# A graph layer whose gathered table holds projected rows, with a rewritten preparation and closing stage

### What is the reference?

```python
# gnn: mean over the incoming edges, then a product
agg = segment_sum(xn[src], dst); deg = segment_sum(1, dst)
gnn = relu(xn @ W_self + (agg / max(deg, 1)) @ W_neigh + b)
# mixer: linear attention on xn, with a gate that has a layer norm of its own
k = softmax(k, over the nodes); out = q @ (k^T v)
gate = sigmoid(gelu((layernorm(xn) * ln_g + ln_b) @ Wg1 + bg1) @ Wg2 + bg2)
mix = (out * gate) @ Wproj + bproj
x2 = x + gnn + mix
# ffn: graph attention over 131072 other edges gives each node's gates for 4 experts
out = x2 + sum_e gate_e * (gelu(layernorm(x2) @ W1[e] + b1[e]) @ W2[e] + b2[e])
```

### Which lines change?

- `prepare`: the table holds `xn @ W_neigh` in place of `xn`. ScalarE makes the normalized rows (VectorE did). The turned rows stay in SBUF (`xnT`). The second transposes (with a diagonal), the products of K and their maxima are gone. The mixer's norm is a factor per row, `r2`. Buffers are doubled or tripled and loops are unrolled.
- `aggregate`: the products of K and their maxima stand beside the first steps. `xnT` is stored to DRAM by one transfer at its start. The gate's hidden rows are multiplied by the broadcast `r2`. `ln_g` goes into `Wg1`, and `ln_b` into its bias. The sort's first part is spread over 20 blocks of steps where it was over 10. The first parts of `base` are loaded near the end.
- `gnn_out`: no transpose of the mean and no product with `W_neigh`. VectorE scales `acc`, adds `base`, makes `x2` and its moments; ScalarE makes the normalized rows; a group's turned rows are copied in 4 pieces and the heads in one. The stores stand on the SP queue.

The diff, cut to its core:

```diff
@@ prepare
-                    V.tensor_tensor(rstd[:, 1, :], rstd[:, 1, :], std[:, 0, :], ALU.mult)
...
-                    for u in range(GT):
-                        V.tensor_scalar(xn[:, u, :], xg[:, u, :], mv[:, u, 0:1], rstd[:, 0, u:u + 1],
-                                        ALU.subtract, ALU.mult).then_inc(s_xn, 1)
-
-                    for u in range(GT):
-                        V.tensor_scalar(diag[:, u, :], c.ident[:], rstd[:, 1, u:u + 1], None, ALU.mult).then_inc(s_diag, 1)
-                    if behind:
-                        maxima(g - 1, g)
...
+                def table(g):
+
+                    for i, (u0, count) in enumerate(HALF):
+                        pe.wait_ge(s_xnT, g * TURNS + (i + 1) * KC)
+                        for u in range(u0, u0 + count):
+                            n = g * GT + u
+                            if n >= 2:
+                                pe.wait_ge(s_tabs, n - 1)
                             for k in range(KC):
-                                last = nc.tensor.matmul(bankK[2 * i + h][:, 0:HB], wk[:, k, D + h * P:D + (h + 1) * P],
-                                                        xnT[:, k, i * HB:(i + 1) * HB], start=(k == 0), stop=(k == KC - 1))
-                    last.then_inc(s_k, 1)
+                                last = nc.tensor.matmul(psT[n % 2][:, 0:D], xnT[:, k, n * P:(n + 1) * P], wneigh[:, k, :],
+                                                        start=(k == 0), stop=(k == KC - 1))
+                            last.then_inc(s_tab, 1)
...
+                    for u in range(GT):
+                        A.activation(xn[:, g % 2, u, :], xg[:, g % XB, u, :], ACT.Identity, bias=shift[:, g % 2, u:u + 1],
+                                     scale=rstd[:, g % 2, u:u + 1]).then_inc(s_xn, 1)
@@ aggregate
+                sp.dma_start(c.xnT_d, xnT[:]).then_inc(s_xst, 16)
...
+                for g in range(BASES):
+                    sp.dma_start(base[:, g], rows_v[:, g * GT:(g + 1) * GT, :]).then_inc(c.s_base[g], 16)
...
+                def scaled(g, i):
+
+                    n = HALF[i][1] * P
+                    v.wait_ge(s_hgp, 2 * g + i + 1)
+                    V.tensor_tensor(hg[:, 0:n], mix[0][0:GATE_H, 0:n], spread[i], ALU.mult).then_inc(s_hgs, 1)
+
+                def kmax(k):
+
+                    for h in range(KC):
+                        v.wait_ge(s_k, KC * k + h + 1)
+                        V.tensor_reduce(bmax[:, h, k:k + 1], psS[:, h * 512:h * 512 + HB], AX_X, ALU.max).then_inc(s_kmax, 1)
...
+                def kmax(k):
+                    for h in range(KC):
+                        if k:
+                            pe.wait_ge(s_kmax, KC * (k - 1) + h + 1)
+                        for d in range(KC):
+                            last = nc.tensor.matmul(psS[:, h * 512:h * 512 + HB], wqkv[:, d, D + h * P:D + (h + 1) * P],
+                                                    xnT[:, d, k * HB:(k + 1) * HB], start=(d == 0), stop=(d == KC - 1))
+                        last.then_inc(s_k, 1)
@@ gnn_out
+                def mean(g):
+
+                    v.wait_ge(c.s_base[g % BASES], 16 * (g // BASES + 1))
+                    for u in range(GT):
+                        n = g * GT + u
+                        V.scalar_tensor_tensor(acc_v[:, n, 0:D], acc_v[:, n, 0:D], rdeg[:, n:n + 1], base[:, g % BASES, u, D:2 * D],
+                                               ALU.mult, ALU.add)
...
-                        v.wait_ge(s_z, g * GT + u + 1 + GT)
-                        nc.vector.tensor_tensor(z[:, u % 2, :], psZ[u % 2][:, 0:D], base[:, u, D:2 * D], ALU.add)
...
-                def turn_mean(g, u):
-                    pe.wait_ge(s_hn, g * GT + u + 1)
-                    pe.wait_ge(s_hnc, slot(g, u))
-                    for k in range(KC):
-                        last = nc.tensor.transpose(psT[u % 2][:, k * P:(k + 1) * P], hn[:, u, k * P:(k + 1) * P], c.ident[:])
...
-                def neighbours(g, u):
-                    pe.wait_ge(s_hnc, g * GT + u + 3)
-                    pe.wait_ge(s_x2, slot(g, u) + GT - 2)
-                    nc.tensor.matmul(psZ[u % 2][:, 0:D], c.ones[0:1, :], b_gnn[:], start=True, stop=False)
-                    for k in range(KC):
-                        last = nc.tensor.matmul(psZ[u % 2][:, 0:D], hnT[:, u, k, :], wneigh[:, k, :],
-                                                start=False, stop=(k == KC - 1))
-                    last.then_inc(s_z, 1)
```

More of the change, by code:

```diff
@@ L358, in prepare @@
         t_rows = sb("st_t_rows", [STEP_G, P], I32)
[L359 to L364, removed]
+        row, src_i, src_f, dst_f = (x[:, 0:STEP_G * P].rearrange("p (g e) -> p g e", g=STEP_G) for x in (
+            nxt[:], src[:], less[:], dst[:].bitcast(F32)))
+        s_keysin, s_num, s_ends, s_endst, s_all, s_chunk, s_rows, s_dec, s_tables, s_t, s_tst = (c.sem("st_" + n) for n in (
+            "keys_in", "num", "ends", "end_st", "all", "chunk", "rows", "dec", "tables", "t", "t_st"))
         ends_d = c.dram("step_ends_d", [LANE])
@@ L372, in _, with load, store @@
             def _(sp):
[L373 to L383, removed]
+                def load(g):
+                    sp.dma_start(xg[:, g % XB], x_v[:, g * GT:(g + 1) * GT, :]).then_inc(s_x[g % XB], 16)
+                def store(g):
+                    sp.wait_ge(s_tabs, (g + 1) * GT)
+                    sp.dma_start(tab_v[:, g * GT:(g + 1) * GT, :], tab[:, g % 2]).then_inc(s_tabst[g % 2], 16)
+                load(0)
+                sp.dma_start(wneigh[:], a["wneigh"].rearrange("(k p) n -> p k n", p=P)).then_inc(s_w, 16)
+                load(1)
+                load(2)
+                for g in range(GROUPS):
+                    if g + XB < GROUPS:
+                        sp.wait_ge(s_xn, (g + 1) * GT)
+                        load(g + XB)
+                    if g:
+                        store(g - 1)
+                store(GROUPS - 1)
+                for i in range(2):
+                    sp.wait_ge(s_tabst[i], 16 * len(range(i, GROUPS, 2)))
             @block.gpsimd
@@ L493, in _ @@
                     v.sem_inc(s_sorted, 1)
-                group(1, False)
+                moments(3)
+                scales(2)
                 v.wait_ge(s_num, 1)
@@ L517, in _ @@
                 v.drain()
-                with v.Fori(3, 5) as g:
-                    group(g, True)
-                group(5, False)
+                moments(5)
+                scales(4)
+                moments(6)
+                scales(5)
+                scales(6)
                 v.wait_ge(s_rows, 16 * STEP_G)
-                V.tensor_scalar(src_i[:], row[:], SRC_MASK, None, ALU.bitwise_and)
-                V.tensor_scalar(row[:], row[:], SRC_BITS, DST_MASK, ALU.logical_shift_right, ALU.bitwise_and)
+                V.tensor_scalar(src_i, row, SRC_MASK, None, ALU.bitwise_and)
@@ L531, in _ @@
-                maxima(4, 5)
+                V.scalar_tensor_tensor(dst_f, bcast(tile[:], 2, P), float(P), dst_f, ALU.mult, ALU.subtract)
+                v.drain()
                 v.sem_inc(s_dec, 1)
[L533 to L536, removed]
+                v.wait_ge(s_tables, 1)
+                V.tensor_copy(t.idx[:], psS[:, 0:STEP_COLS])
@@ L537, in _ @@
+                V.tensor_copy(t.nloc[:], psD[:, 0:STEP_COLS])
+                V.tensor_copy(t_rows[:], psD[0:STEP_G, 1024 - P:1024])
                 v.drain()
                 v.sem_inc(s_t, 1)
[L539 to L547, removed]
@@ L549, in _ @@
             @block.tensor
             def _(pe):
-                pe.wait_ge(s_row, 16)
                 def turns(g):
[L556 to L568, removed]
@@ L570, in k_of @@
-                def k_of(g):
-                    pe.wait_ge(s_evA, g * TURNS + TURNS + KC)
-                    pe.wait_ge(s_kmax, g + 1)
-                    for i in range(2):
-                        for h in range(KC):
+                    for j in range(TURNS):
+                        (u0, n), k = HALF[j // KC], j % KC
+                        pe.wait_ge(s_xn, g * GT + u0 + n)
+                        if g * TURNS + j >= KC:
+                            pe.wait_ge(s_xnT, g * TURNS + j - KC + 1)
+                        for u in range(n):
+                            last = nc.tensor.transpose(psA[k][:, u * P:(u + 1) * P], xn[:, g % 2, u0 + u, k * P:(k + 1) * P], c.ident[:])
+                        last.then_inc(s_turn, 1)
@@ L589, in _ @@
                         srt.turn_from(pe, 1, 2 * m)
-                with pe.Fori(1, 5) as g:
-                    turns(g)
-                    k_of(g)
-                turns(5)
+                for g in range(1, GROUPS - 1):
+                    turns(g + 1)
+                    table(g)
                 pe.wait_ge(s_dec, 1)
                 for g in range(STEP_G):
-                    nc.tensor.transpose(psK[:, g * P:(g + 1) * P], src_f[:, g, :], c.ident[:])
```

(230 more changed lines are left out.)

486 lines of the change are left out of this document (205 added, 281 removed).

### What did one profiled run look like?

How to read it: one execution, slowest core, us unless ns; L and a number is a source line. 1 busy time by engine, 2 the same in 40 slices (tenths; PEclk the granted TensorE clock), 3 DMA queues, 4 the chain that set the end, 5 groups by cost and what they waited for, 6 DMA issues and landing times. The chain is left out here.

```text
span 2523.4 us, 29562 instructions
## 1 busy us (share of the span) xinstructions
PE 1954.9 (77%) x8013; PEld 1337.7 (53%) x8013; DVE 1362.9 (54%) x2665; ACT 899.3 (36%) x1977; POOL 1531.9 (61%) x1568
## 2 busy tenths in 40 slices
PE   5756889958887987895489859999999999930444
PEld 3534456545555655564256546767666767720323
DVE  5746643356666666675553444434636354542489
ACT  2343456545455545554022313232333232311110
POOL 2167777777777777777100067777777777774700
PEclk8977899979989998897675879999999999965555
DMA  6653444444455445543233462231222223221936
GB/s 198 242 169 101 125 125 133 120 146 144 143 164 175 142 140 167 174 118 116 71 121 102 150 214 46 54 90 39 76 54 72 70 41 76 54 46 25 292 120 212
DMA packets 207849, 307.23 MB, mean 122 GB/s; under 512 B 44289, under 2 KB 151663, under 8 KB 206446
## 3 DMA queue, kind: packets, MB, share of 16 engines
q0 software_dynamic: 63792, 121.66, 19.0%
q1 hardware_dynamic: 93134, 119.40, 14.8%
q10 hardware_dynamic: 50800, 64.83, 7.2%
HBM read 213.58 MB, written 92.20 MB: 121 GB/s over the span
## 5 line engine op out<-in xcount | busy, mean ns | idle before, releaser
L809 POOL DMA_INDIRECT ag_msg<-xn_tab,step_src x832 | 817.8, 983 | 253.7 <-issue 246.1
L1698 POOL DMA_INDIRECT edge_rows<-hx_d,gat_src x656 | 634.6, 967 | 209.1 <-issue 209.1
L830 DVE TENSOR_TENSOR acc<-acc,ag_ps 128x257 f32 x832 | 352.0, 423 | 384.7 <-PE ag_ps L995 267.3
L995 PE MATMUL ag_ps<-ag_msg,ag_hot 128*128 128x257 f32 x1664 | 470.9, 430 | 94.8 <-DMA ag_msg<-xn_tab,step_src 52.1
L995 PEld LDWEIGHTS ag_ps<-ag_msg,ag_hot 128*128 128x128 f32 x1664 | 335.3, 213 | 216.6 <-DVE acc L830 88.6
L1871 PE MATMUL ex_psF<-ex_yT,ex_w 128*128 128x448 f32 x896 | 346.5, 544 | 34.7 <-DMA ex_b<-in_b_dram 27.2
L1883 PE MATMUL ex_psY<-ex_w,ex_hh 128*128 128x256 f32 x1568 | 345.4, 381 | 7.3 <-ACT ex_hh L1921 7.2
L1883 PEld LDWEIGHTS ex_psY<-ex_w,ex_hh 128*128 128x128 f32 x1568 | 295.7, 190 | 54.1 <-ACT ex_hh L1921 15.1
L1810 DVE TENSOR_TENSOR hi_one_low<-hi_numbers,hi_low 128x2048 bf16<-128x2048 f32 x64 | 146.4, 2287 | 299.8 <-PE hi_ps L1890 299.7
L1146 ACT ACTIVATE gat_self<-iota_row,step_nloc 128x128 f32<-128x128 f32 x832 | 254.4, 388 | 88.3 <-PE ag_ps L995 71.3
L1871 PEld LDWEIGHTS ex_psF<-ex_yT,ex_w 128*128 128x128 f32 x896 | 169.4, 191 | 194.6 <-issue 150.7
(11 more groups left out here) (368 smaller groups left out, 2333.9 us busy)
## 6 DMA issues: line engine op xcount, KB each, us to landing
y_d<-ex_yo ACTq DMA_DIRECT2D x28, 896.0 KB, 4.1
co_rows<-y_d SPq DMA_DIRECT2D x28, 896.0 KB, 12.1
ag_msg<-xn_tab,step_src POOLq DMA_INDIRECT x832
edge_rows<-hx_d,gat_src POOLq DMA_INDIRECT x656
xT<-xnT_d SPq DMA_DIRECT2D x14, 512.0 KB, 4.4
base_d<-rows ACTq DMA_DIRECT2D x7, 1024.0 KB, 9.4
go_base<-base_d SPq DMA_DIRECT2D x7, 1024.0 KB, 6.2
sums_d<-edge_rows SPq DMA_DIRECT2D x5, 1344.0 KB, 4.8
```

The costliest lines, as they stand in the source:

```text
L809: pool.indirect_dma_start(msg[:, q, u, 0:D], None, c.xn_tab, bass.IndirectOffsetOnAxis(ap=t.idx[:, at:at + 1], axis=0)).then_inc(s_g[q], 16)
L830: V.tensor_tensor(own, own, bank[u % BANKS][:, 0:ROWW], ALU.add).then_inc(s_acc, 1)
L995: nc.tensor.matmul(bank[u % BANKS][:, 0:ROWW], hot[:, k, u, :], msg[:, k, u, :], start=True, stop=True).then_inc(s_mm, 1)
L1698: pool.indirect_dma_start(G[:, j % RING, w, :], None, c.hx_d, bass.IndirectOffsetOnAxis(ap=plan.idx[:, at + w:at + w + 1], axis=0)).then_i ...
```

### How long did it take before?

| what | value |
|---|---|
| median of 3 runs | 2546.93 us (2540.26 to 2549.12) |
| profiled execution, time | 2525.42 us |
| profiled execution, span | 2523.4 us |
| TensorE (PE) busy | 1954.9 us, 77% |
| VectorE (DVE) busy | 1362.9 us, 54% |
| ScalarE (ACT) busy | 899.3 us, 36% |
| GpSimd (POOL) busy | 1531.9 us, 61% |
| moved by DMA | 307.23 MB |

### Did it help?

Faster: a run takes 5.3% less time than it did.

The changed kernel took 2414.03 us (2409.77 to 2422.57, 4 runs), the kernel before beside it 2548.02 us (2540.26 to 2561.02, 4 runs). The ratio is 0.9473 with a 95% interval of 0.9426 to 0.9521: 134 us faster, inside the stated range of 2352 to 2436 us, and 22 us slower than the point forecast. Ratios go by the runs at the usual granted clock: one of the four runs of the kernel before without its product, further down, was slower (2500.10 us, mean clock 0.77 where the others have 0.85) and is left out of its ratio.

The account below looks back on a forecast made before the run. The prediction took the gather engine to set the pace in the long middle, with savings possible before the first gather and after the last. Its sum was 2547 - 45 - 115 + 5 = 2392 us, range 2352 to 2436.

Parts of the forecast that it names:

- The closing stage would fall from 225 to 110 us: After the last gather: the chain through TensorE, with its product, transposes and copies, goes; saving 115 us.
- The first stage would fall from 140 to 95 us: Before the first gather: second transposes, scaled diagonals and K products leave, table products and copies come in; saving 45 us.
- The gathers' stretch would grow by 5 us: Middle: 832 gathers keep number and size; maxima's matmuls, reductions and the 6.4 MB store have slack; 5 us allowed.
- The rival that each gather be held back by 0.2 us: Middle: added products, reductions and store cost 166 us more, kernel near 2558 us; chance of slower 0.03.

Follow-up runs that it names:

- the second trace: The kernel before, unchanged, traced once more: 2560.49 us, with a span of 2558.3 us.
- the first pair of traces: The first profiled executions of the kernel before and the kernel after: 2525.42 and 2422.57 us, spans 2523.4 and 2420.8 us.

### Why was the prediction right, and where its terms were off?

The main cause of the 134 us is the closing stage, where VectorE no longer waits for a product on TensorE. The stage took 225.5 and 258.8 us in two traces of the kernel before, and 98.7 us after. VectorE's additions there waited 84.2 and 116.0 us for the product with `W_neigh`. With that product, its transposes and its copies taken out of the old kernel (VectorE scales the sums itself), and the rest of the stage as it was, the stage took 141.6 us and the kernel 2443.25 us against 2529.14 us. The other 43 us came with the rest of the stage's rewriting: buffers in pairs, rows normalized on ScalarE and a new order of the stores, which were not tried one by one.

- **The closing stage would fall from 225 to 110 us.** Right in its mechanism, a chain through TensorE that goes, and 11 us too long: it took 98.7 us. VectorE's work was put at 10 us per group and is 8.8 us (1305.34 to 1314.12), which over seven groups is 8 of the 11. The forecast read the wait as 3.31 us for each tile, from one row; over the 49 tiles it was 84.2 us, 1.7 us each. TensorE runs at a granted clock of 0.50 there too, but VectorE no longer waits for it.
- **The baseline, and luck.** The forecast took 225 us from one trace. In the second trace of the same kernel the stage took 258.8 us, with the granted clock near 0.50 for longer (105 matmuls in 40 us against 180 at 0.91). By its terms the forecast missed by 52 us: 39 us in the first stage and 26 in the gathers' stretch on one side, 12 in the closing stage and 1 in the rest on the other. The 102.6 us between the first pair of traces, taken off the 2546.93 us, would have given 2444 us, outside the stated range. Some 30 us of that came back because the traced execution of before was 21.5 us quicker than the timed median and that of after 8.5 us slower than its own. So it is in part luck that the time fell into the range. Beside the second trace the span fell by 137.5 us; against the later seven runs of before (2529.14 us) the change is worth 115 us.
- **The first stage would fall from 140 to 95 us.** This is the step that failed: it fell to 133.7 us, a saving of 6 in place of 45. The forecast was 15 us of start, 10 us for each of seven groups, counted as if the engines ran beside each other, and 8 us of last store. ScalarE and TensorE work by turns: seven rows are normalized (3.5 us), turned, and then seven table tiles are copied, most of them after a wait of 0.49 us or more for their product. From 52.90 to 106.47 us four groups take 13.4 us each. Seven times 3.4 us is 24 us of the 39 us that were missed. Another 7 us are the start (the first rows are normalized at 21.78 us, not 15), because VectorE takes the second group's moments, which wait for a load, ahead of the first group's scales. Some 9 us are ScalarE's idle time before the third group: VectorE makes that group's scales only behind the check of the sort, whose answer it gets at 43.45 us after 13.53 us of waiting, and then passes 5.76 us in which nothing that the profile shows is waited for. With the table's products and copies left out these 9 us stayed (9.96 us), and the first gather came at 97.58 us. So the rest of the change takes 42 us off the stage, and the new product took 36 of them back.
- **The gathers' stretch would grow by 5 us.** It grew by 31.2 us. The 832 gathers themselves took 11.9 us more (997 ns each against 983), GpSimd's idle time before them grew by 8.9 us (253.7 to 262.6), and from the last gather's start to the closing stage it took 10.2 us more (37.2 against 27.0). The forecast named the maxima and the large store, and passed over the multiplication of the gate's hidden rows by the norm's factor. The slack was judged by the gather engine, which hardly ever waits; but VectorE's loop beside the sort already took 84.2 us a round, against 83 us for the round's 64 gathers. The multiplication, 0.6 us of work and 0.5 us of waiting for TensorE twice a round, came on top, and a round took 88.3 us (85.2 us with it left out). In three late rounds a gather then waited 2.6 to 3.7 us for a buffer. With the multiplication left out the gathers' work and idle time were 819.1 and 253.7 us, the stretch was 1105.9 us and the kernel took 2402.00 us. Of the 9 us that remain, 7.6 lie behind the last gather. The gathers hide two differences that cancel there: the first 320 take 9.5 us more than before (in the kernel after 10.0: 416.7 us where they took 406.7, 0.997 us for one where it took 0.968), the later ones 8.1 us less. The maxima end at 229 us and the store before them; the first 128 gathers, which run beside both, hold only 3 of the 10 us. The sort is spread over twice as many blocks of steps there; whether that is the reason was not tried.
- **The rival that each gather be held back by 0.2 us** did not come: from the first gather to the last it took 21 us more, 0.025 us for each of the 832.

Before and after, nearly all of the idle time between gathers is "issue" (246.1 of 253.7 us and 247.5 of 262.6), and a gather's row ends after about 1 us. The Trainium skill (Perfetto Trace Analysis, DMA Instruction — SWDGE (GPSIMD)) says of such a transfer that the end the profiler shows is that of writing its descriptors, not of moving the data. No run here tests that; TensorE waited 25.6 us in all 832 steps after for rows to land.

### What carries over to other kernels?

Moving a product ahead of a gather pays where it leaves a chain in which another engine waits for every tile, and its price is what it makes of the stage that it moves to: here 36 us came in where 84 to 117 us went. Slack has to be read per loop and per engine: before the change VectorE's loop of 84 us beside 83 us of gathers had none, though VectorE was busy for only 57.8 us of the 90 us from 740 us on. And a stage that waits for TensorE at a changing clock should be read from two traces before its length goes into a sum.

### What did the runs show of the hardware?

One stage of the same program took 225.5 us in one execution and 258.8 us in another, all else the same within 1.5 us; the mean time of the same 256-column matmul there was 537 and 625 ns. In the closing stage after, the granted clock was 0.52 in a window in which TensorE was busy for 13.4 of 38 us, and still 0.50 in the next, with 38.0 of 40 us. A round of VectorE's loop begins with 6.1 to 7.7 us in which nothing that the profile shows is waited for ("issue"), in the kernel before, in the kernel after and in that without the multiplication.
